# Waits of each TensorE job reordered: bank first, weights next, newest data last

## The chip, the cores and the metric

The kernel runs on all eight cores of one Trainium2 chip. Every core does the same program on its own 256 of 2,048 rows, and no core talks to another. The time is the device time of the slowest core in microseconds (us). TensorE (PE; its weight loads are a row of their own, PEld), VectorE (DVE), ScalarE (ACT), GpSimd (POOL) and SyncE (SP) each run their own list of instructions in order and meet only at semaphores.

## The reference, cut to what matters

One decoder layer in float32 with three parts, each followed by a residual sum and a layer norm:

```
# 1. memory attention, 8 heads of 128, 256 memory rows
Q, K, V = layernorm(x) @ Wq.T, mn @ Wk.T, mn @ Wv.T
xi = Q
for _ in range(3):
    w  = entmax15((xi @ K.T) * beta)
    xi = w @ V
x = norm(x + xi @ Wo.T)
# 2. latent attention, 16 heads, 64 context rows per batch
scores = (x's latent queries) . (rotated context's keys)
x = norm(x + softmax(scores) @ context, through w_kc_kv and Wo)
# 3. one dense layer
x = norm(x + x @ (weight * scale).T + bias)
```

## The kernel before, in words

A core's 256 rows are two tiles of 128. Each tile has an attention thread, named 0 and 1 (part 1 up to `xi`), and a later thread, named t and u (the output projection of part 1, then parts 2 and 3). A thread p prepares what both tiles share: keys k, queries q, values v, and products of weights called n, m, a, b and kv_t. A thread f checks that the entmax solver converged. The string of letters `TURNS` fixes by hand in which order each engine takes the next job of each thread; jobs of one engine never overtake one another.

A job of TensorE is one function branch: it waits on some semaphores, issues its matmuls into a bank of PSUM (the eight accumulators' memory, eight banks), and raises a semaphore. Three kinds of wait stand ahead of the matmuls. `bank_free(bank, ...)` (from L914 on) waits until whoever used that bank last has been read out; it looks up the last user in the dictionary `used`, and by its kind waits at L919 (prep), L925 (project, project_lat, dense), L927 (scores_lat), L929 (contexts), L933 (turn_x, queries, turn_probs, turn_dense), L935 (scores), L937 (turn) or L939 (xi). `emptied_of(pe, kind, i)` (L385) waits for a prepared weight to have been copied to SBUF. The third kind waits for the newest data: `lat_there` (what ACT or DVE copied out of the job before), `row_step`, `row_pool`. Each such `wait_ge` is an instruction of its own on TensorE; in three attention jobs the newest data is waited for by the first matmul itself (`_wait_ge` on the instruction).

The banks: scores take 0 to 3 in turn, turns and xi 4 and 5 in turn, tile t's later jobs 6 and 7, tile u's 0 and 1 (`LATENT_BANKS`). In the later threads the jobs of one tile follow each other through the same two banks: turn_x, queries 0 and 1, scores_lat, turn_probs 0 and 1, contexts, project_lat, turn_dense, dense. At the end of the run TensorE's order is: scores_lat of t, turn_x of u, queries 0 and 1 of u, turn_probs 0 and 1 of t, scores_lat of u, contexts and project_lat of t, turn_probs 0 and 1 and contexts of u, turn_worst of f, project_lat of u, turn_dense and dense of t, turn_dense and dense of u. Early on, at s = 0, the xi jobs of tile 0 follow its four turns, so xi 0 and 1 take over banks from turns 2 and 3, and xi 2 and 3 from xi 0 and 1; tile 1's four scores take over banks 0 to 3 from tile 0's.

Lines of matmuls in the rows: scores L953, turn L961, xi L973, project L990, turn_x L998, queries L1007, scores_lat L1019, turn_probs L1028, contexts L1039, project_lat L1049, turn_dense L1055, dense L1062. Lines of copies out of PSUM: turn_x L590, queries half 1 L771, probs_out half 0 L601 (ACT) and half 1 L790 (DVE), contexts_out half 0 L604 (ACT), xi_t L582 (ACT). The softmax's last product is L855 (POOL, half 0) and L786 (DVE, half 1).

Of the kernel before, what the change touches and what calls it, by code (L numbers as in the profile page):

```python
# [50 lines left out]
LATENT_BANKS = ((6, 7), (0, 1))  # L51
# [205 lines left out]
def decoder_kernel(nc, ins, out):  # L257
    with ExitStack() as ctx:
# [128 lines left out]
        def programs(plan, w):  # L387
# [522 lines left out]
            def pe_program(pe):  # L910
# [31 lines left out]
                def attend(j, what):  # L942
                    stage, s, e, k = what
                    heads = (2 * k, 2 * k + 1)
                    bank = slots[str(j), what]
                    if stage == "scores":
                        if s == 0 and plan.fast:
                            emptied_of(pe, "k", k)
                            emptied_of(pe, "q", k)
                        bank_free(bank, str(j), what)  # L950
                        for h in heads:
# [5 lines left out]
                    elif stage == "turn":  # L957
# [7 lines left out]
                        ins_.then_inc(w.weights_turned[j], 1)  # L965
                    elif stage == "xi":
                        if plan.fast and s == 0:
                            for i in range(2):
                                emptied_of(pe, "v", 2 * (k // 2) + i)
                        bank_free(bank, str(j), what)  # L970
                        for h in heads:
# [7 lines left out]
                def later(c, what):  # L979
                    stage, s, e, q = what  # L980
                    j = "tu".index(c)
                    one, two = LATENT_BANKS[j]
                    if stage == "project":
# [8 lines left out]
                        if q < PAIRS - 1:  # L992
                            return
                    elif stage == "turn_x":
                        pe.wait_ge(w.row_step[j], ROW["norm", 0, 0])
                        bank_free(one, c, what)
                        for t in range(CT):
                            ins_ = transpose(chunks(j)[:, t, :], row[:, j, P * t:P * (t + 1)], ident)  # L998
                    elif stage == "queries":
                        pe.wait_ge(*lat_there(j, "x_out"))  # L1000
                        if plan.fast:
                            for i in range(4):
                                emptied_of(pe, "a", i)
                        bank_free(LATENT_BANKS[j][q], c, what)
                        for g in range(4 * q, 4 * q + 4):
                            for t in range(CT):
                                ins_ = matmul(chunks(j)[:, g, :], latent_q[:, t, P * g:P * (g + 1)], row_t[:, j, t, :],  # L1007
                                              start=(t == 0), stop=(t == CT - 1))
                    elif stage == "scores_lat":
                        for half in range(2):  # L1010
                            pe.wait_ge(*lat_there(j, "queries_out", half))
                        if plan.fast:
                            emptied_of(pe, "kv_t", 0)
                        bank_free(one, c, what)
                        bank_free(two, c, what)
                        for g in range(CHUNKS):
                            for odd, b in ((0, 0), (1, 1), (0, 1), (1, 0)):
                                head, at = (slice(XD * n, XD * (n + 1)) for n in (odd, b))
                                ins_ = matmul(banks[at, LATENT_BANKS[j][odd], XD * g:XD * (g + 1)], lat_q_t[j][head, g, at],  # L1019
                                              kv_diag_t[head, j, b, head], start=True, stop=True)  # L1020
                    elif stage == "turn_probs":
                        if q:
                            pe.wait_ge(w.row_step[j], ROW["normalise", 0, q])
                        else:
                            pe.wait_ge(w.row_pool[j], POOLED["normalise", 0, q])
                        bank_free(LATENT_BANKS[j][q], c, what)
                        for g in range(4 * q, 4 * q + 4):
                            ins_ = transpose(chunks(j)[:, g, :], probs[j][:, 2 * g:2 * g + 2, :].rearrange("p h l -> p (h l)"),  # L1028
                                             ident)
                    elif stage == "contexts":  # L1030
                        for half in range(2):
                            pe.wait_ge(*lat_there(j, "probs_out", half))
                        bank_free(one, c, what)
                        bank_free(two, c, what)
                        for b in range(2):
                            at = slice(XD * b, XD * (b + 1))
                            for odd, side in ((0, 0), (1, 1), (0, 1), (1, 0)):
                                head, to = (slice(XD * n, XD * (n + 1)) for n in (odd, side))
                                ins_ = matmul(chunks(j)[to, 4 * odd:4 * odd + 4, at], kv_diag[head, j, b, head],  # L1039
                                              probs_t[j][head, 4 * side:4 * side + 4, at], start=True, stop=True)  # L1040
                    elif stage == "project_lat":
                        if plan.fast:
                            for i in range(4):
                                emptied_of(pe, "b", i)
                        bank_free(one, c, what)
                        for g in range(CHUNKS):
                            if g % 4 == 0:
                                pe.wait_ge(*lat_there(j, "contexts_out", g // 4))
                            ins_ = matmul(banks[:, one, 0:HID], lat_c_t[j][:, g, :], latent_o[:, g, :], start=(g == 0),  # L1049
                                          stop=(g == CHUNKS - 1))  # L1050
                    elif stage == "turn_dense":
                        pe.wait_ge(w.row_step[j], ROW["norm", 1, 0])
                        bank_free(one, c, what)
                        for t in range(CT):
                            ins_ = transpose(chunks(j)[:, t, :], row[:, j, P * t:P * (t + 1)], ident)  # L1055
                    elif stage == "dense":
                        pe.wait_ge(*lat_there(j, "dense_in"))
                        if plan.fast:
                            pe.wait_ge(ffn_ready, CT)
                        bank_free(two, c, what)  # L1060
                        for t in range(CT):
                            ins_ = matmul(banks[:, two, 0:HID], row_t[:, j, t, :], ffn_wt[:, t, :], start=(t == 0),  # L1062
                                          stop=(t == CT - 1))
# [200 lines left out]
```

## Time and profile before

| what | value |
|---|---|
| median of 3 runs | 188.43 us (188.23 to 189.04) |
| profiled execution: span of the slowest core (core 3) | 186.9 us |
| spans of the eight cores | 183.4 to 186.9 us |
| PE, PEld busy on core 3 | 147.7 us (79%), 126.1 us (67%) |
| DVE, ACT, POOL busy on core 3 | 132.6 us (71%), 97.3 us (52%), 15.7 us (8%) |
| the profiled execution's mean granted TensorE clock, core 3 | 0.865 |

The span runs from the first to the last instruction; of the profiled execution this span is its own time that the profile gives, and the median of the three runs is 1.5 us above it. Waits on a semaphore are not counted as busy. In the chain of waits, the stretch named "issue" ahead of a TensorE piece is the time from the end of the instruction that released it to its own start.

### The profile page before, as it was taken

How to read it: one execution, taken by the hardware profiler on the slowest of the kernel's cores; microseconds unless marked ns; L12 is line 12 of the kernel's file. 1: busy time of each engine (PE TensorE's matmuls, PEld its weight loads, DVE VectorE, ACT ScalarE, POOL GpSimd, SP SyncE). 2: the span in 40 equal slices, each digit the busy share in tenths (PEclk: the TensorE clock that was granted, in tenths of full speed). 3: DMA queues.
4: the chain of work that ended last, by engine and by line, in shares of the span. 5: the costliest groups of instructions: out<-in, count | busy, mean ns of one | idle time of the engine just before them, and what ended most of it. 6: DMA issues, size and time to landing. Idle time of an engine off the chain costs nothing.

```text
span 186.9 us, 3161 instructions; the slowest of 8 cores (183.4 to 186.9 us)
## 1 busy us (share of the span) xinstructions
PE 147.7 (79%) x995; PEld 126.1 (67%) x995; DVE 132.6 (71%) x437; ACT 97.3 (52%) x226; POOL 15.7 (8%) x50
## 2 busy tenths in 40 slices
PE   0299999527789896998989998999999397968420
PEld 0178867326678896977868997979898295846210
DVE  1504369999989699999788899998302867861750
ACT  3440227795885949685858948896511223210000
POOL 2000017000000300000000000000100120210510
PEclk9999999955599999558999995589999969987955
DMA  4899999460000001416000000000000000000001
GB/s 96 149 394 311 318 311 219 140 188 0 0 0 4 0 5 25 144 44 181 0 5 0 2 4 0 0 0 4 0 2 4 0 0 4 0 0 0 5 21 48
DMA packets 3269, 12.26 MB, mean 66 GB/s; under 512 B 368, under 2 KB 1136, under 8 KB 2416
## 3 DMA queue, kind: packets, MB, share of 16 engines
q1 hardware_dynamic: 3248, 12.00, 22.4%
q8 instruction: 11, 0.18, 0.4%
q14 instruction: 10, 0.08, 0.2%
HBM read 11.74 MB, written 0.26 MB: 64 GB/s over the span
## 4 chain that ended last, share of the span: by engine, by line
PE 57%; DVE 21%; ACT 11%; issue 5%; DMA 2%; POOL 1%; SPq 0%; ACTq 0%; DVEq 0%
PE banks L973 8%; PE banks L1129 8%; DVE moments L675 7%; PE banks L961 6%; PE banks L953 5%; PE banks L1049 5%; PE banks L1007 5%; DVE top L643 4%; PE banks L1092 4%; PE banks L990 4%; ACT resid L562 3%; ACT resid L569 3%; PE banks L1085 2%; DMA x<-x_dram 2%; ACT weights_t L578 2%
## 5 line engine op out<-in xcount | busy, mean ns | idle before, releaser
L675 DVE BATCH_NORM_STATS2 moments<-resid 128x6 f32<-128x512 f32 x72 | 47.6, 695 | 4.8 <-ACT resid L569 2.1
L569 ACT ACTIVATE resid<-resid,neg_u 128x256 f32<-128x256 f32 x84 | 35.5, 497 | 9.5 <-DVE neg_u L709 5.9
L973 PE MATMUL banks<-weights_t,v 128*128 128x128 f32 x192 | 24.1, 279 | 1.9 <-ACT weights_t L578 1.2
L973 PEld LDWEIGHTS banks<-weights_t,v 128*128 128x128 f32 x192 | 22.7, 191 | 3.5 <-ACT weights_t L578 2.2
L562 ACT ACTIVATE resid<-banks,neg_low 128x256 f32<-128x256 f32 x48 | 18.4, 483 | 6.0 <-DVE neg_low L661 6.0
L643 DVE MAX8 top<-banks 128x8 f32<-128x256 f32 x48 | 18.0, 419 | 2.6 <-PE banks L953 2.3
L961 PE MATMUL banks<-consts,resid 128*128 128x128 f32 x96 | 16.5, 322 | 3.5 <-DVE resid L667 2.9
L961 PEld LDWEIGHTS banks<-consts,resid 128*128 128x128 f32 x96 | 13.4, 169 | 6.9 <-DVE resid L667 4.3
L667 DVE TENSOR_SCALAR resid<-resid,neg_u 128x256 f32<-128x256 f32 x60 | 17.5, 346 | 0.2
L578 ACT ACTIVATE weights_t<-banks 128x512 f32<-128x512 f32 x24 | 13.7, 600 | 7.5 <-PE banks L961 7.4
L1129 PE MATMUL banks<-wk,xwq 128*128 128x64 f32 x64 | 14.1, 422 | 2.7 <-ACT wk L440 2.7
L1129 PEld LDWEIGHTS banks<-wk,xwq 128*128 128x128 f32 x64 | 13.8, 332 | 2.9 <-issue 2.9
L953 PE MATMUL banks<-k_t,xi_t 128*128 128x256 f32 x64 | 14.9, 381 | 0.0
L953 PEld LDWEIGHTS banks<-k_t,xi_t 128*128 128x128 f32 x64 | 11.7, 190 | 1.7 <-issue 0.4
L1111 PE MATMUL banks<-wkr,wqr 64*96 64x64 f32 x64 | 7.9, 307 | 5.2 <-ACT latent_o L440 5.2
L1111 PEld LDWEIGHTS banks<-wkr,wqr 64*96 64x96 f32 x64 | 7.5, 218 | 6.0 <-issue 6.0
L582 ACT ACTIVATE xi_t<-banks 128x256 f32<-128x256 f32 x24 | 9.1, 382 | 4.1 <-PE banks L973 4.1
L1049 PE MATMUL banks<-latent_o,resid 128*128 128x256 f32 x32 | 9.1, 447 | 1.7 <-ACT resid L604 1.7
L1007 PE MATMUL banks<-row_t,latent_q 128*128 128x128 f32 x64 | 9.2, 313 | 1.1 <-ACT row_t L590 1.1
L1007 PEld LDWEIGHTS banks<-row_t,latent_q 128*128 128x128 f32 x64 | 9.0, 227 | 1.4 <-issue 1.3
L840 POOL TENSOR_TENSOR span<-top,neg_low 128x8 f32<-128x8 f32 x6 | 1.2, 208 | 100.0 <-DVE neg_low L661 100.0
L1049 PEld LDWEIGHTS banks<-latent_o,resid 128*128 128x128 f32 x32 | 7.1, 226 | 3.5 <-issue 2.3
(120 smaller groups left out, 205.4 us busy)
## 6 DMA issues: line engine op xcount, KB each, us to landing
xwo<-xwo_dram SPq DMA_DIRECT2D x2, 1024.0 KB, 10.2
xwq<-xwq_dram SPq DMA_DIRECT2D x2, 1024.0 KB, 15.1
kcq<-kcq_dram SPq DMA_DIRECT2D x2, 768.0 KB, 13.5
wo<-wo_dram SPq DMA_DIRECT2D x1, 1024.0 KB, 11.7
wq<-wq_dram SPq DMA_DIRECT2D x1, 768.0 KB, 9.7
wqr<-wqr_dram SPq DMA_DIRECT2D x1, 768.0 KB, 15.6
wv<-wv_dram SPq DMA_DIRECT2D x1, 512.0 KB, 10.5
kckv<-kckv_dram SPq DMA_DIRECT2D x1, 512.0 KB, 15.2
```

The lines of the kernel that those rows point to most:

```text
L562: ins_ = nc.scalar.activation(by_head(resid0, j)[:, h, :], bank[:, h % 2, :], ACT.Relu, bias=neg_low[:, j, h:h + 1])._wait_ge(w.bound_step ...
L569: ins_ = nc.scalar.activation(by_head(resid, j)[:, h, :], by_head(resid0, j)[:, h, :], ACT.Relu, bias=neg_u[:, j, h:h + 1])._wait_ge(w.sol ...
L578: nc.scalar.activation(weights_t[:, j, 2 * k:2 * k + 2, :], halves(slots[str(j), ("turn", s, 0, k)]), ACT.Square)._wait_ge(w.weights_turne ...
L643: ins_ = nc.vector.max(top[:, j, h, :], bank[:, h % 2, :])._wait_ge(w.scores_ready[j], pair_count(s, k))
L667: ins_ = nc.vector.tensor_scalar(by_head(resid, j)[:, h, :], by_head(resid0, j)[:, h, :], neg_u[:, j, h:h + 1], 0.0, ALU.add, ALU.max)._wa ...
L675: ins_ = nc.vector.bn_stats(moments[:, j, 2 * k:2 * k + 2, :].rearrange("p h m -> p (h m)"), r.rearrange("p h n -> p n h"))._wait_ge(there ...
L953: ins_ = matmul(halves(bank)[:, h % 2, :], query, k_t[:, h, :], start=True, stop=True)
L961: ins_ = transpose(quarters(bank)[:, 2 * (h % 2) + t, :], by_head(resid, j)[:, h, P * t:P * (t + 1)], ident)
L973: ins_ = matmul(quarters(bank)[:, h % 2, :], v[:, t, P * h:P * (h + 1)], weights_t[:, j, h, P * t:P * (t + 1)], start=(t == 0), stop=(t == ...
L1007: ins_ = matmul(chunks(j)[:, g, :], latent_q[:, t, P * g:P * (g + 1)], row_t[:, j, t, :], start=(t == 0), stop=(t == CT - 1))
L1049: ins_ = matmul(banks[:, one, 0:HID], lat_c_t[j][:, g, :], latent_o[:, g, :], start=(g == 0), stop=(g == CHUNKS - 1))
L1129: ins_ = matmul(bank[:, at:at + XD], xwq[:, h % XHALF, P * c:P * (c + 1)], m_sb[:, h, :], start=True, stop=True)
```

## The change

In the branches of TensorE's program, lines are moved; the matmuls, their order, and the orders of the other engines stay. `bank_free` goes first, `emptied_of` (or another old weight) next, the wait for the newest data last. Where the newest data is waited for by the matmul itself, only the two others change places. In `queries` the four `emptied_of` waits are now made for the first half (q = 0) alone.

```diff
 # scores
+                        bank_free(bank, str(j), what)
                         if s == 0 and plan.fast:
                             emptied_of(pe, "k", k)
                             emptied_of(pe, "q", k)
-                        bank_free(bank, str(j), what)
 # xi
+                        bank_free(bank, str(j), what)
                         if plan.fast and s == 0:
                             for i in range(2):
                                 emptied_of(pe, "v", 2 * (k // 2) + i)
-                        bank_free(bank, str(j), what)
 # turn_x
-                        pe.wait_ge(w.row_step[j], ROW["norm", 0, 0])
                         bank_free(one, c, what)
+                        pe.wait_ge(w.row_step[j], ROW["norm", 0, 0])
 # queries
-                        pe.wait_ge(*lat_there(j, "x_out"))
-                        if plan.fast:
+                        bank_free(LATENT_BANKS[j][q], c, what)
+                        if plan.fast and not q:
                             for i in range(4):
                                 emptied_of(pe, "a", i)
-                        bank_free(LATENT_BANKS[j][q], c, what)
+                        pe.wait_ge(*lat_there(j, "x_out"))
 # scores_lat
+                        bank_free(one, c, what)
+                        bank_free(two, c, what)
+                        if plan.fast:
+                            emptied_of(pe, "kv_t", 0)
                         for half in range(2):
                             pe.wait_ge(*lat_there(j, "queries_out", half))
-                        if plan.fast:
-                            emptied_of(pe, "kv_t", 0)
-                        bank_free(one, c, what)
-                        bank_free(two, c, what)
 # turn_probs
+                        bank_free(LATENT_BANKS[j][q], c, what)
                         if q:
                             pe.wait_ge(w.row_step[j], ROW["normalise", 0, q])
                         else:
                             pe.wait_ge(w.row_pool[j], POOLED["normalise", 0, q])
-                        bank_free(LATENT_BANKS[j][q], c, what)
 # contexts
+                        bank_free(one, c, what)
+                        bank_free(two, c, what)
                         for half in range(2):
                             pe.wait_ge(*lat_there(j, "probs_out", half))
-                        bank_free(one, c, what)
-                        bank_free(two, c, what)
 # project_lat
+                        bank_free(one, c, what)
                         if plan.fast:
                             for i in range(4):
                                 emptied_of(pe, "b", i)
-                        bank_free(one, c, what)
                         for g in range(CHUNKS):
                             if g % 4 == 0:
                                 pe.wait_ge(*lat_there(j, "contexts_out", g // 4))
 # turn_dense
-                        pe.wait_ge(w.row_step[j], ROW["norm", 1, 0])
                         bank_free(one, c, what)
+                        pe.wait_ge(w.row_step[j], ROW["norm", 1, 0])
 # dense
-                        pe.wait_ge(*lat_there(j, "dense_in"))
+                        bank_free(two, c, what)
                         if plan.fast:
                             pe.wait_ge(ffn_ready, CT)
-                        bank_free(two, c, what)
+                        pe.wait_ge(*lat_there(j, "dense_in"))
```

## Rows read from the trace of the kernel before

**Rows 1.** Spans and granted clock of the cores (span, mean clock).
```profile
core 3: 186.9 us, clock 0.865
...
core 5: 183.5 us, clock 0.866
```
**Rows 2.** The page, part 4: shares of the span on the chain, by engine.
```profile
PE 57%; DVE 21%; ACT 11%; issue 5%; DMA 2%; POOL 1%; SPq 0%; ACTq 0%; DVEq 0%
```
**Rows 3.** Chain of waits, 142 to 187 us (start us, us, what).
```profile
147.31 0.25 issue
...
148.39 0.66 issue
149.06 5.44 PE banks L1007 x32
...
158.60 0.30 issue
158.89 3.69 PE banks L1049 x16
...
166.54 0.24 issue
166.78 5.39 PE banks L1049 x16
...
175.60 0.24 issue
...
176.68 0.35 issue
177.03 1.85 PE banks L1062 x4
```
**Rows 4.** Chain of waits, 49 to 75 us.
```profile
54.06 0.14 issue
54.20 2.19 PE banks L973 x16
...
63.74 0.28 ACT xi_t L582 x2
```
**Rows 5.** Waits by line, windows 164.9:166 and 166:167 (duration ns min/median/max, first to last start).
```profile
L385 PEldq EVENT_SEMAPHORE  x4: 51/51/51, 165.2 to 165.5; - x4
...
L929 PEldq EVENT_SEMAPHORE  x1: 51/51/51, 166.6 to 166.6; - x1
...
L1048 PEldq EVENT_SEMAPHORE  x2: 51/51/51, 166.7 to 166.8; - x2
```
**Rows 6.** Timeline, 28 to 31 us (start us, us, engine, line, operation [idle before]).
```profile
28.45 2.75 PE L953 MATMUL banks<-k_t,q_t 128*128 128x256 f32 x12
...
29.69 0.75 DVE L643 MAX8 top<-banks 128x8 f32<-128x256 f32 x2
```
**Rows 7.** Timeline, 61.5 to 66.5 us.
```profile
61.94 2.02 PE L973 MATMUL banks<-weights_t,v 128*128 128x128 f32 x16 [0.34 <-ACT weights_t L578]
...
63.60 0.79 ACT L582 ACTIVATE xi_t<-banks 128x256 f32<-128x256 f32 x2
```
**Rows 8.** Timeline, 136 to 187 us.
```profile
154.22 0.91 PEld L1028 LDWEIGHTS banks<-consts,resid 128*128 128x128 f32 x8
...
158.86 3.32 PEld L1049 LDWEIGHTS banks<-latent_o,resid 128*128 128x128 f32 x16 [1.39 <-issue]
...
161.22 1.04 POOL L855 TENSOR_TENSOR resid<-resid,row_inv 128x512 f32<-128x512 f32 x1 [9.33 <-DVE row_inv L783]
...
162.49 0.97 PEld L1028 LDWEIGHTS banks<-consts,resid 128*128 128x128 f32 x8 [0.30 <-issue]
```
**Rows 9.** Stretches of core 3: length, busy by engine, then granted clock, DMA.
```profile
74.86:85.10 10.24, 10.12 (x46) 8.90 (x47) 10.17 (x43) 7.06 (x18) 0.00 (x0) 0.50 0.41 110
...
167.02:170.43 3.41, 3.41 (x9) 2.68 (x9) 0.37 (x1) 0.00 (x0) 0.00 (x0) 0.50 0.00 0
```
**Rows 10.** The same view of core 5.
```profile
167.00:170.00 3.00, 2.89 (x15) 2.29 (x13) 0.22 (x1) 0.08 (x1) 0.00 (x0) 1.00 0.00 0
```

More of the change, by code:

```diff
@@ L1041, in later @@
                     elif stage == "project_lat":
+                        bank_free(one, c, what)
                         if plan.fast:
@@ L1044, in later @@
                                 emptied_of(pe, "b", i)
-                        bank_free(one, c, what)
                         for g in range(CHUNKS):
@@ L1051, in later @@
                     elif stage == "turn_dense":
+                        bank_free(one, c, what)
                         pe.wait_ge(w.row_step[j], ROW["norm", 1, 0])
-                        bank_free(one, c, what)
                         for t in range(CT):
```

## The prediction

> **What bounds the kernel now.** I read the cores first [rows 1]: spans differ by 3.4 us at almost the same mean clock, so one slow core sets the time, and core 3 is the one to read. The chain by engine comes next [rows 2]: over half of it is PE, and 5% is "issue", time in which the next instruction already has its data but has not begun. The change can only touch that part, so the third view is the chain piece by piece over the end of the run [rows 3]. There the reader is to look at the "issue" ahead of each TensorE piece and to set it beside the code, counting the wait instructions that stand behind the one that was released last. The xi job waits for its bank last of all and pays 0.14 us [rows 4]. turn_x of u (at 147.31) waits for the norm and then for its bank, one wait behind: 0.25. dense (L1062) has two behind: 0.35. queries (L1007) has five: 0.66 [rows 3]. So each standalone wait that is still to be passed after the release costs (0.66 - 0.14) / 5 = 0.104 us, although it is satisfied. A wait passed earlier costs nothing: project_lat of u passes its four L385 waits at 165.2 to 165.5, while it has to stand until 166.6 for its bank [rows 5].
>
> So the question in each job is which wait is released last, and the answer is not always the one named "newest data". **The bank's reader can be the producer of that data.** In the later threads successive jobs of a tile use the same two banks, and `bank_free` waits for the copy that emptied them; where that copy also makes the next job's input, both waits have the same semaphore and value. Whichever comes first then stands until the release, and everything after it is paid.
>
> **The change part by part**, on the chain of core 3, at 0.104 us a wait.
>
> turn_x of u, turn_dense of u: the bank's reader is the residual sum, well before the norm. One wait goes from behind to ahead: 2 x 0.104 = -0.21. dense of u: bank two was emptied by contexts_out, long before; both others go ahead: -0.21. The same jobs of t, and turn_probs, run behind other TensorE work, where the waits are passed meanwhile: 0.
>
> queries: bank one's last user is turn_x, whose reader is x_out, which is also the data. Before: x_out, four old, bank. After: bank (standing for x_out), four old, x_out. Five behind both times: 0. The four waits dropped for q = 1 run beside the 16 products of q = 0: 0, or -0.42 if they did hold PE up, against which the unbroken piece of 32 products speaks [rows 3]. scores_lat and contexts: the banks' readers are queries_out and probs_out, the data itself; three and two behind both times: 0.
>
> project_lat: bank one's last user is contexts, its reader contexts_out half 0, the data. Before, the four weights come first, the bank then stands, one wait is behind: 0.24 for u, 0.30 for t [rows 3]. After, the bank stands first and four weights and the data wait follow: five behind, as in queries, 0.66. That is +4 x 0.104 = +0.42 for each tile. For u it is all on the chain: +0.42. For t part of it is swallowed by the next job: the weight loads of L1049 end at 158.86 + 3.32 = 162.18, while turn_probs of u could load only at 162.49, since its softmax product on POOL came at 161.22 + 1.04 = 162.26 [rows 8]. Moved by 0.42, L1049's loads end at 162.60, the eight transposes follow at about 162.63 and take 0.91, as those of t did [rows 8]: end 163.54 against 162.49 + 0.97 = 163.46. So +0.08 is left.
>
> scores at s = 0 (tile 1): the bank is read out by ACT late, while k and q are long there; two waits get behind it: +0.21 on the first pair. Twelve products in 2.75 us end their first pair near 28.45 + 0.16 + 2.59 / 3 = 29.47, with 0.16 for the tail of a product; DVE takes it up at 29.69, after other work [rows 6]. Delayed it ends at 29.68, and later pairs have more room: 0, with +0.21 as the upper end if DVE has less slack than that.
>
> xi at s = 0: two v waits get behind the bank in eight jobs. Tile 0's xi 2 stands on the chain, for the copy of xi 0: its 0.14 [rows 4] becomes 0.35: +0.21. Its xi 0 and 1 end before ACT, busy with the solver, takes them up: 0. Tile 1's xi 0 and 1 end at 61.94 + 2.02 = 63.96, and ACT copies the second of them from about 64.00 (two copies in 0.79 us from 63.60) [rows 7]; those copies are on the chain [rows 4]. There is no slack, so another +0.21; if ACT has a little, less.
>
> **The sum**: -0.21 - 0.21 + 0.42 + 0.08 + 0.21 + 0.21 = +0.50 us on a span of 186.9. The span is 1.5 us under the median of the runs; that stretch holds none of these jobs, so the sum goes on the median: 188.9.
>
> The clock gives some of it back. From 74.86 to 85.10 and from 167.02 to 170.43 the granted clock is 0.50 [rows 9], its lower level (1.2 of 2.4 GHz). If these stretches stay where they are, work that starts later spends less time in them. project_lat of u at full clock takes 3.69 us (that of t); that of u takes 5.39 [rows 3], being inside the second stretch. Beginning 0.8 later, it loses half of 0.8 - 0.24 us of slow clock fewer: -0.28. At 85.10 the same would save at most half of 0.42. How much of it holds depends on where these stretches lie in the changed run, which I cannot foresee; I take 0.1 off in all. Forecast: 188.8 us, +0.2%.
>
> The price of a wait bounds the sum. Its own row shows 51 ns [rows 5]; the dearest single step is 0.30 - 0.14 = 0.16, at L1049 of t [rows 3]. Between them the net of +0.50 would be +0.25 to +0.77. The nearest rows are the four gaps that lie on one line, so I stay with 0.104. The Trainium skill (Advanced Engine Details and Errata, Network/Comms) gives 50 to 100 ns for reading a semaphore from a sequencer; by its lower end the sum, as an estimate, is +0.24, by its upper end +0.48. The rows here lie at or just over the upper end.
>
> **Rivals.**
>
> *The words hold.* If the banks in question are free before the data, nothing old stays behind a release. Then turn_x, turn_dense and dense gain 0.42 as above, queries of u gains 5 x 0.104 = 0.52, scores_lat of u 0.31, contexts of u 0.21, project_lat 2 x 0.10: -1.66, time 186.8. For it: 0.66 us ahead of L1007 is a large gap, plainly made of waits. Against it: the reader that `bank_free` looks up is, by name, the producer of the data. 5%.
>
> *Only the gains show.* What is added early is hidden by ACT and DVE, and project_lat's added 0.42 of u falls into the slow stretch and is mostly paid back by it: -0.42 + 0.08 + 0.14 = -0.2, time 188.2; with both early terms hidden and no payback at all +0.08. For it: the slack at 64.0 is read to 0.04 us. Against it: xi 2 at 54.06 stands openly on the chain. 13%, still within 0.5%.
>
> *The clock takes a further stretch (the slower side).* The gaps ahead of both project_lat grow by 0.42 us each, between 157 and 167, where PE already pauses often. If core 3 is granted the lower clock in one more stretch like that of 167.02 to 170.43, the price is that of the two project_lat: 5.39 - 3.69 = 1.70 us. With the sum: 188.8 + 1.7 = 190.5. It decides from the point where the slowest core shows, in the view by stretches between 153 and 177 us, more than one such stretch at 0.50. For it: core 5, with the same program, keeps 1.00 where core 3 falls to 0.50 [rows 9, 10], so the grant hangs on little. Against it: the slowest core already is one of those that lost a stretch, and a later start can as well shift work out of a slow stretch. 20%. The Trainium skill (TensorE: Matmul & The Clock Gate, "HAM oscillation") says that pauses between groups of matmuls bring the lower clock back; by that rule more pause is never a help, which is this rival's direction.
>
> **How the numbers follow.** The forecast, +0.1 to +0.9 (all terms paid, project_lat of t in full: 0.42 more than 0.08, makes +0.84), holds 62%: its own range is 188.4 to 189.3. About 0.5%, or 0.94 us, is what a measurement of this kernel can tell from no change; the three runs before already differ by 0.8. So the forecast and "only the gains" fall within it. The range takes in "only the gains" with the runs' own spread of some 0.3 below it (187.9), and reaches up into the clock's case to 190.3, leaving out its upper half and "the words hold". Slower by over 0.5%: the clock's 20%, plus 2% for a forecast with every term at its upper bound. Faster by over 0.5%: "the words hold" and 2% for a clock stretch that is lost on the slowest core, 7%. The same: 71%.
>
> **What would show each step.** In the profile after: "issue" of about 0.14 ahead of turn_x and turn_dense of u and 0.14 ahead of dense of u; still 0.66 ahead of queries of u and about 0.35 ahead of contexts of u; 0.66 ahead of both project_lat. L385's waits of project_lat are passed right after L929, not before. Early, 0.35 in place of 0.14 ahead of xi 2 of tile 0. turn_probs of u begins its loads right behind L1049's, without the 0.30 idle. Wrong it would be if the gap ahead of project_lat stayed near 0.24 (then a wait's place is no cost there), if queries fell to 0.14 (then the bank is free earlier than I read), or if the granted clock of the slowest core changed by a whole stretch, which outweighs all of these terms.

## The result, and the profile after

The changed kernel takes 190.31 us, the median of 20 runs (189.31 to 191.58); the kernel before takes 188.28 (20 runs, 186.23 to 190.76). The ratio is 1.0148, 95% interval 1.012 to 1.0176. This ratio, and every ratio and mean span below, leaves out executions in the slower state that the chip falls into at times whatever the kernel, while the medians take all, so it is not their quotient. The change makes the kernel slower, by 2.0 us in the medians and 2.8 by the ratio, and the time lies just above the top of the predicted range.

The cores of the kernel after (span, mean granted clock), as in [rows 1]:

```profile
core 2: 189.0 us, clock 0.851
...
core 5: 184.1 us, clock 0.891
```

The slowest core is at 0.851, where [rows 1] had 0.865. Part 4 of the page, the counterpart of [rows 2]:

```profile
PE 59%; DVE 25%; ACT 5%; issue 5%; DMA 2%; POOL 1%; SPq 0%; ACTq 0%; DVEq 0%
```

The "issue" that the change could touch has the same 5%. PE grew from 57 to 59%, though the kernel has not one matmul more; DVE's and ACT's shares together stayed near a third (32 and 30%), as the chain only moved from one to the other. The chain of waits of core 2 after, the counterpart of [rows 3]:

```profile
148.78 0.14 issue
...
149.76 0.67 issue
150.43 6.67 PE banks L1007 x32
...
157.97 0.35 issue
...
161.23 0.67 issue
161.90 3.69 PE banks L1049 x16
165.59 0.89 PE banks L1028 x8
...
167.20 0.35 issue
...
169.31 0.67 issue
169.97 5.39 PE banks L1049 x16
...
178.80 0.14 issue
...
179.77 0.14 issue
179.91 1.65 PE banks L1062 x4
```

Read the gaps first. turn_x of u went from 0.25 to 0.14, turn_dense from 0.24 to 0.14, dense from 0.35 to 0.14. queries stayed at 0.66 to 0.67. Both project_lat rose, from 0.30 and 0.24 to 0.67. Then read the pieces: L1007, the same 32 products, went from 5.44 to 6.67. The view by stretches shows why (length; busy PE, PEld, DVE, ACT, POOL; granted clock, DMA share, GB/s):

```profile
149.60:156.40 6.80, 5.97 (x28) 6.01 (x29) 4.18 (x8) 2.01 (x4) 1.04 (x1) 0.50 0.00 0
156.50:170.00 13.50, 9.61 (x136) 7.52 (x134) 10.42 (x24) 3.54 (x6) 1.59 (x2) 1.00 0.00 1
170.10:173.50 3.40, 3.40 (x9) 2.66 (x10) 0.07 (x1) 0.00 (x0) 0.00 (x0) 0.50 0.00 0
```

The lower level (0.50, that is 1.2 of 2.4 GHz) holds over the whole of queries of u. On core 3 before, the same job got the mixture that gives 5.44 us:

```profile
149.06:154.50 5.44, 5.44 (x34) 5.44 (x35) 3.25 (x7) 1.45 (x3) 1.04 (x1) 0.69 0.00 0
```

The stretch near 170 is the one of [rows 9]. So the slowest core did not gain a stretch; it got a longer one.

Setting the slowest core after (2) beside the slowest before (3), job by job, gives the account. "Sum" is how much later core 2 has got to the point named, "step" what was added since the line above; the last column is the same step between the middle cores (medians over the eight cores of each kernel).

```
up to                                   sum     step    step, middle core
values' products before tile 1's scores -0.17   -0.17   -0.48
scores at s=0 of tile 1                 +0.21   +0.38   +0.38
tile 0's turns, before its xi           +0.04   -0.17   -0.17
behind tile 0's xi                      +0.57   +0.53   +0.41
start of tile 1's xi                    +0.78   +0.21   +0.21
later scores, at 92 us                  +1.22   +0.44   +0.27
scores_lat of t, 145 us                 +1.48   +0.26   -0.14
queries of u                            +1.37   -0.11   -0.06
turn_probs of t, right behind queries   +2.60   +1.23   +0.71
project_lat of t                        +3.00   +0.40   +0.42
contexts of u                           +2.77   -0.23   -0.30
project_lat of u                        +3.19   +0.42   +0.43
last dense of u                         +2.88   -0.31   +0.26
end of the span                         +2.06   -0.82   +0.27
```

The first line is the start, which differs by some tenths from profile to profile. The steps of 0.38, 0.53, 0.21, 0.40 and 0.42 stand where waits were added; of the 0.53 some 0.1 is clock, as core 2 is at the lower level until 54.0, and the middle core has 0.41. At 92 us core 2 has left a low stretch that is longer than that of [rows 9], 13.7 us in place of 10.2 (74.5 to 88.2). 1.23, and on the middle core 0.71, are the clock in queries. On the middle core the stretch near 167 to 170 adds 0.57 more, between project_lat of u and the job behind it: 7 of 8 cores have that stretch, before 4 of 8. (Of the -0.82 at the end 0.2 is the last products, 1.65 us in place of 1.85, and 0.6 the time from DVE's last row to the end of the span, 4.4 us in place of 5.0; the middle core does not show it.)

One early step is larger than its waits. TensorE's loads for tile 1's first pair of scores, in the timeline, before (core 3) and after (core 2); the bracket is the idle before:

```profile
28.34 2.46 PEld L953 LDWEIGHTS banks<-k_t,q_t 128*128 128x128 f32 x12 [0.56 <-issue]
```

```profile
28.56 2.46 PEld L953 LDWEIGHTS banks<-k_t,q_t 128*128 128x128 f32 x12 [0.94 <-issue]
```

0.94 - 0.56 = 0.38, where two waits at 0.106 make 0.21. The next line of the table gives 0.17 of it back.

The waits of project_lat of t after, by line, the counterpart of [rows 5] (duration, first to last start):

```profile
L929 PEldq EVENT_SEMAPHORE  x1: 51/51/51, 161.3 to 161.3; - x1
...
L385 PEldq EVENT_SEMAPHORE  x4: 51/51/51, 161.4 to 161.7; - x4
```

The four L385 now stand behind L929's release, at 161.37, 161.47, 161.58 and 161.69: one every 0.106 us, though each records 51 ns.

### The profile page after: what moved, and what is told of

Same layout as the page of the kernel before. It is cut to its first block, busy times and chain, and to the rows that moved or that the text cites. A ratio compares the mean times of both kernels' runs of the same rounds, so it can differ in the third digit from the quotient of the medians.

```text
span 189.0 us, 3153 instructions; the slowest of 8 cores (184.1 to 189.0 us)
## 1 busy us (share of the span) xinstructions
PE 150.7 (80%) x995; PEld 128.9 (68%) x995; DVE 132.9 (70%) x437; ACT 97.3 (51%) x226; POOL 15.7 (8%) x50
## 4 chain that ended last, share of the span: by engine, by line
PE 59%; DVE 25%; ACT 5%; issue 5%; DMA 2%; POOL 1%; SPq 0%; ACTq 0%; DVEq 0%
PE banks L973 11%; DVE moments L675 9%; PE banks L961 9%; PE banks L953 6%; PE banks L1007 5%; PE banks L1049 5%; DVE top L643 4%; PE banks L1092 4%; PE banks L1129 4%; PE banks L990 4%; PE banks L1085 2%; DMA x<-x_dram 2%; DVE resid L667 2%; ACT resid L569 2%; PE banks L1111 2%
## 5 line engine op out<-in xcount | busy, mean ns | idle before, releaser
L973 PE MATMUL banks<-weights_t,v 128*128 128x128 f32 x192 | 25.3, 288 | 0.9 <-ACT weights_t L578 0.6
L973 PEld LDWEIGHTS banks<-weights_t,v 128*128 128x128 f32 x192 | 24.0, 201 | 2.7 <-ACT weights_t L578 2.1
L961 PE MATMUL banks<-consts,resid 128*128 128x128 f32 x96 | 18.2, 350 | 3.7 <-DVE resid L667 3.4
L961 PEld LDWEIGHTS banks<-consts,resid 128*128 128x128 f32 x96 | 14.4, 180 | 7.4 <-DVE resid L667 4.9
L1129 PE MATMUL banks<-wk,xwq 128*128 128x64 f32 x64 | 13.2, 403 | 2.7 <-ACT wk L440 2.7
L1129 PEld LDWEIGHTS banks<-wk,xwq 128*128 128x128 f32 x64 | 12.9, 313 | 2.9 <-issue 2.9
L1007 PE MATMUL banks<-row_t,latent_q 128*128 128x128 f32 x64 | 10.4, 340 | 1.1 <-ACT row_t L590 1.1
L1007 PEld LDWEIGHTS banks<-row_t,latent_q 128*128 128x128 f32 x64 | 10.2, 254 | 1.4 <-issue 1.3
L1049 PE MATMUL banks<-latent_o,resid 128*128 128x256 f32 x32 | 9.1, 447 | 2.5 <-ACT resid L604 2.5
L1049 PEld LDWEIGHTS banks<-latent_o,resid 128*128 128x128 f32 x32 | 7.1, 226 | 4.3 <-issue 3.0
## 6 DMA issues: line engine op xcount, KB each, us to landing
wo<-wo_dram SPq DMA_DIRECT2D x1, 1024.0 KB, 13.7
```

Of the source, the lines that this page charges most:

```text
L961: ins_ = transpose(quarters(bank)[:, 2 * (h % 2) + t, :], by_head(resid, j)[:, h, P * t:P * (t + 1)], ident)
L973: ins_ = matmul(quarters(bank)[:, h % 2, :], v[:, t, P * h:P * (h + 1)], weights_t[:, j, h, P * t:P * (t + 1)], start=(t == 0), stop=(t == ...
L1129: ins_ = matmul(bank[:, at:at + XD], xwq[:, h % XHALF, P * c:P * (c + 1)], m_sb[:, h, :], start=True, stop=True)
```

## The experiments

The question was which part makes the 2 us: the waits by themselves, or the granted clock; and if the clock, which part of the change moves it. Four readings run through all ten: the ratio to the kernel before on the same chip (188.29, 187.33 and 188.22 us on the three chips used); the mean span over all eight cores against before on that chip, which doesn't hang on one unlucky core; the time at the lower clock per core ("low"), against before in the same runs; and, in the profile, how many cores have queries of u long (6.05 to 6.56 us, counted to the start of the job behind it, 0.16 less than the piece of the chain), middle (5.06 to 5.28) or undisturbed (3.65), and how many have the stretch near 167. "Low" is an estimate from each run's spans and mean granted clocks, 2 x (1 - clock) x span, as if every reduced clock were 0.50. For the change itself the spans of before on its chip are not on record, so its two numbers are ranges against the three chips.

The last two columns are one execution of each kernel, and cores change places from execution to execution: that of "all but project_lat" had the lowest mean clock of its twelve runs, that of "old weights first" is the slowest of its six (187.87 us), that of "xi of tile 0 alone" lies 1.9 us above its median.

```
kernel                       us      ratio [95%]              mean span     low           queries l/m/u  near 167
before                     188.28   1                            0             0            1/5/2        4
after                      190.31   1.0148 [1.012, 1.0176]     +2.5 to +3.3  +4.4 to +5.5  6/2/0        7
all but project_lat        188.82   1.0036 [0.9999, 1.0073]    +1.1          +2.9          8/0/0        0
all but scores and xi      188.75   1.004  [1.0, 1.0079]       +0.2          -0.3          1/4/3        2
scores and xi alone        189.19   1.0059 [1.0026, 1.0093]    +1.8          +2.4          4/4/0        4
old weights first          185.87   0.9888 [0.9829, 0.9948]    -2.1          -0.4          2/0/6        0
project_lat alone          188.57   1.0019 [0.9968, 1.0071]    +0.5          -0.1          0/4/4        2
xi of tile 0 alone         187.75   1.002  [0.9985, 1.0056]    +1.2          +2.5          3/4/1        3
xi, v waits twice          190.07   1.0163 [1.0096, 1.023]     +2.5          +3.7          7/0/1        3
old weights first, early   185.61   0.9917 [0.988, 0.9953]     -1.0          +0.5          0/7/1        0
after, seven waits late    190.63   1.0157 [1.0099, 1.0216]    +1.4          -0.9          0/3/5        1
before, seven waits late   189.68   1.0086 [1.0044, 1.0127]    +1.8          +2.1          1/5/2        4
```

(In the row "old weights first" three cores fall to the lower level only behind project_lat of u, in the tail.)

### All but project_lat

Everything of the change but project_lat, which keeps its old order.

```diff
 # project_lat, against after
-                        bank_free(one, c, what)
                         if plan.fast:
                             for i in range(4):
                                 emptied_of(pe, "b", i)
+                        bank_free(one, c, what)
```

> The changed kernel with project_lat's waits put back in their old order (four weights, then the bank). Waits theory: only the price of 0.106 us for each wait behind a release counts; 0.42 + 0.14 us go and the kernel lands at the time of before, +0.0 us (ratio 1.000). Early-clock theory: the added waits of the early xi jobs also change where TensorE is granted its lower clock late in the run (6.8 us instead of 3.4 us around queries of u); then this kernel keeps +1.0 us or more over before (ratio 1.005 to 1.010). Late-clock theory: the longer pauses ahead of project_lat cost a stretch of low clock; then this kernel is at before, and the whole difference of the changed kernel (+1.5 to +2.8 us) goes.

Measured: 188.82 us, 1.5 below after. The chain of core 3:

```profile
150.15 6.67 PE banks L1007 x32
...
160.94 0.24 issue
161.19 3.69 PE banks L1049 x16
...
168.78 0.24 issue
169.02 3.71 PE banks L1049 x16
```

In this execution queries are as long as after's, on all eight cores; but the gaps ahead of project_lat are 0.24 again, and project_lat of u runs at full clock on all eight, 3.71 in place of 5.39. Against before the middle core loses 1.44 us in queries here and gets 0.94 back at project_lat of u: long queries alone do not make the 2 us. So project_lat's new order costs 2 x 0.43 of waits, of which some 0.6 stays on the path, and with queries long it brings the stretch near 167. It does not lengthen queries.

### All but scores and xi

```diff
 # scores and xi, against after
-                            bank_free(bank, str(j), what)
                             ... the old weights' waits ...
+                            bank_free(bank, str(j), what)
```

> The changed kernel with the scores and xi jobs put back in their old order; the late jobs stay changed. Waits theory: +0.5 - 0.42 = +0.1 us over before (ratio 1.000). Early-clock theory: the stretch at queries of u is as in before, so at most +0.3 us (ratio 1.000 to 1.002). Late-clock theory: +1.5 us or more (ratio 1.008 and up).

Measured: 188.75 us, one core with long queries in place of six, and no more time at the lower clock than before. The early part is what lengthens queries, 90 us later.

### Scores and xi alone

The converse, on the kernel before.

```diff
 # scores and xi, against before
+                        bank_free(bank, str(j), what)
                         ... the old weights' waits ...
-                        bank_free(bank, str(j), what)
```

> The kernel before with only the scores and xi jobs in the new order. Waits theory: +0.4 us (ratio 1.002). Early-clock theory: +1.0 to +2.0 us (ratio 1.005 to 1.011), with a low clock of 6.8 us instead of 3.4 us around queries of u on most cores. Late-clock theory: +0.4 us (ratio 1.002).

Measured: 189.19 us, mean span +1.8, four cores with long queries. The chain of its core 0:

```profile
148.72 0.66 issue
149.38 6.41 PE banks L1007 x32
...
160.13 3.69 PE banks L1049 x16
...
168.07 5.39 PE banks L1049 x16
```

Here nothing of the later threads is changed: queries have their old 0.66 and still 6.41 us. Two of the four cores with long queries, this one among them, also have the stretch near 167, though project_lat has its old 0.24; so its new order is not the only way there. The waits themselves show as +0.76 on the middle core by the start of tile 1's xi; the rest of the +1.8 fits the 2.4 us more at the lower clock, of which at half the clock up to 1.2 are lost. The two halves add up to 1.0%, 0.6% for this one and 0.4% for the one above, where the change has 1.5%; the intervals do not rule out that they add up.

### Old weights first

The order that the prediction's reading calls for: old weights first; a bank only where its reader is not the producer of the data (else its wait says the same thing twice); the data last. Attention is left as before.

```diff
 # against before
+                def taken(bank, c, what):
+                    used[bank] = c, what
 # queries
-                        pe.wait_ge(*lat_there(j, "x_out"))
-                        if plan.fast:
-                            for i in range(4):
-                                emptied_of(pe, "a", i)
-                        bank_free(LATENT_BANKS[j][q], c, what)
+                        if q:
+                            bank_free(two, c, what)
+                        else:
+                            taken(one, c, what)
+                            if plan.fast:
+                                for i in range(4):
+                                    emptied_of(pe, "a", i)
+                            pe.wait_ge(*lat_there(j, "x_out"))
 # scores_lat, contexts: taken() for both banks, then kv_t, the data last
 # project_lat: the four "b" waits, taken(), then the data
 # turn_x, turn_probs, turn_dense, dense: as in the change
```

> The order by what is released last: old weights first, then the bank only where its reader is not the producer of the data, the data last; the attention jobs as in the kernel before. On the chain of the end 5 waits go from behind a release in queries of u, 3 in scores_lat, 2 in contexts, 1 in each project_lat, 1 each in turn_x and turn_dense, 2 in dense. Waits theory: -0.52 - 0.32 - 0.21 - 0.11 - 0.11 - 0.11 - 0.21 = -1.6 us (ratio 0.9915). Clock theories: the same plus or minus one stretch of lower clock of 3.4 us in the tail, worth up to 1.7 us on the cores that gain or lose it (ratio 0.983 to 1.000).

Measured: 185.87 us, ratio 0.9888 (0.9829 to 0.9948): faster than both kernels. The chain of its core 0 (queries are L1014 here, project_lat L1056):

```profile
148.16 0.14 issue
148.30 3.81 PE banks L1014 x32
...
161.71 0.14 issue
...
163.60 0.14 issue
163.74 3.71 PE banks L1056 x16
```

Every gap that was 0.24 to 0.66 is 0.14. The waits alone were expected to be worth some 1.6 us; 2.4 came in the medians, 2.1 in the ratio and in the mean span. Whether the difference is real is not shown: the interval reaches from 1.0 to 3.2 us, and over the runs the time at the lower clock fell by 0.4 us only, though six cores of the profile have undisturbed queries. That the order "old, then newest" pays is shown by the gaps and the time.

### project_lat alone

```diff
 # project_lat, against before
+                        bank_free(one, c, what)
                         if plan.fast:
                             for i in range(4):
                                 emptied_of(pe, "b", i)
-                        bank_free(one, c, what)
```

> The kernel before with project_lat's waits alone in the new order: the bank ahead of the four weights. Waits theory: 0.42 us for u and 0.08 to 0.14 us for t, +0.5 us (ratio 1.003). Clock theory: the longer pauses ahead of project_lat bring the low stretch near 167 us on more cores than the four of eight of before; +1.0 to +2.0 us (ratio 1.005 to 1.011).

Measured: 188.57 us, ratio 1.0019 (0.9968 to 1.0071), mean span +0.5: that is its waits, and the time at the lower clock is that of before. No core has long queries, and the stretch near 167 comes on two cores, on four before. Without the early part, project_lat's pauses bring no further stretch. (Cores 2 and 3 of this profile have a third granted clock, 0.81, in much of 164 to 177 us, and core 2's project_lat of u takes 4.47 us at it; none of the other profiles shows it.)

### xi of tile 0 alone

```diff
 # xi, against before
+                        if j == 0:
+                            bank_free(bank, str(j), what)
                         ... the v waits ...
-                        bank_free(bank, str(j), what)
+                        if j:
+                            bank_free(bank, str(j), what)
```

> The kernel before with the new order in the xi jobs of tile 0 alone (its xi 2 stands on the chain near 54 us). Waits theory: +0.2 us (ratio 1.001). Clock theory: half of the early delay also moves some cores into a low stretch of 6.8 us at queries of u; the mean span of the cores rises by 0.5 us or more, the time by +0.4 to +0.9 us (ratio 1.002 to 1.005).

Measured: 187.75 us, ratio 1.002 (0.9985 to 1.0056), mean span +1.2. Behind tile 0's xi the middle core has lost 0.36 us, all that this kernel adds. The mean span moves by three times that, the time at the lower clock by 2.5 us, and three cores have long queries. A dose of 0.36 us moves some cores; the time of the slowest core is not clear of noise.

### xi, with the v waits twice

```diff
 # xi, against before, bank first
-                            for i in range(2):
+                            for i in (0, 1, 0, 1):
                                 emptied_of(pe, "v", 2 * (k // 2) + i)
```

> The kernel before with the xi jobs in the new order and the two v waits made twice, so four satisfied waits behind the bank instead of two. Waits theory: twice the early term, +0.85 us (ratio 1.0045). Clock theory, if every further delay adds low clock: +1.8 us or more (ratio 1.010); if what counts is where the late jobs fall against the clock's own stretches, it can also come out below the single delay (+0.9 us).

Measured: 190.07 us, ratio 1.0163, mean span +2.5, seven cores with long queries. The waits show as +0.87 us behind tile 0's xi and +0.42 at tile 1's, 1.29 in all. This kernel has nothing of the change's later part, and by the ratio it loses as much as the whole change.

### Old weights first, with the early part

```diff
 # scores and xi, against "old weights first"
+                        bank_free(bank, str(j), what)
                         ... the old weights' waits ...
-                        bank_free(bank, str(j), what)
```

> The kernel with old weights first (185.9 us) with the early scores and xi jobs in the new order of the changed kernel. Waits theory: +0.42 us on 185.9, so 186.3 us (ratio to before 0.9895). Clock theory: +0.9 us or more as in the early part alone, 186.8 us or more (ratio 0.992 and up).

Measured: 185.61 us, ratio 0.9917 (0.988 to 0.9953). In us it lies below both expectations, but the kernel before is faster on this chip too (187.33); by the ratio neither is ruled out. The early part costs about 1.1 us of mean span here too (-1.0 against -2.1), but none of the cores has long queries: seven have the middle length and none the stretch near 167. In the time of the slowest core no loss is shown, as the two intervals overlap. In the mean span the early part was a loss in each of the three pairs that differ by it.

### After, with seven satisfied waits late

The granted clocks of all cores, side by side, gave a theory of place. In every core the granted clock rises for the last time ahead of the end part between 121 and 126 us. Counted from there, the start of turn_x of u says how long queries will be. The table has all 80 cores of the ten kernels other than the two with old weights first (16 of them, from the last two kernels, came after the theory and fall into the same bands). Of the 16 cores of the two left out, where queries begin 0.5 us sooner behind turn_x, six do not fit: four at 23.3 to 23.4 took 5.06 to 5.10 us, two at 24.6 and 24.8 took 3.65. The bands hold for one order of the later jobs only.

```
turn_x of u starts after the rise   cores   queries of u
22.6 to 22.8 us                       8     5.09 to 5.18
23.2 to 23.9                         31     6.05 to 6.51
24.1 to 24.5                         18     3.65
24.6 to 25.6                         23     5.27 to 5.28
```

After has six cores in the second band, all but project_lat eight, seven of the double; before has one. More delay is therefore not always worse: 0.74 us more should carry cores from the second band into the third. Seven waits that are long satisfied are put ahead of one turn job of tile 1 near 131 us, behind the rise.

```diff
 # turn, against after
                         bank_free(bank, str(j), what)
+                        if plan.fast and (j, s, k) == (1, 2, 2):
+                            for _ in range(7):
+                                emptied_of(pe, "v", 0)
```

> The changed kernel with seven more satisfied waits behind the bank of one turn of tile 1 (s = 2, pair 2), on the chain near 131 us. Waits theory: +0.74 us over the changed kernel, 191.0 us (ratio to before 1.015 to 1.020). Place theory (what the clock grants queries of u hangs on how long after its last rise turn_x of u begins; in eighty cores seen so far 23.2 to 23.9 us after it brings 6.8 us of low clock, 24.1 to 24.5 us none): the six of eight cores that began at 23.2 to 23.65 move to 23.95 to 24.4, their queries of u fall from 6.4 to 3.65 us, and the kernel gets faster in spite of the waits: 187.5 to 189 us, mean span of the cores 1.5 us or more under that of the changed kernel (186.7).

Measured: 190.63 us, ratio 1.0157: the time is after's, not the 187.5 to 189 expected. By cores it did what the theory says. No core has long queries; five started turn_x at 24.1 to 24.5 and took 3.65 us (3.81 in the chain). The mean span is 185.5 us, where 185.2 or less was expected; after's is 186.7, with 0.74 us less of waits and 5.4 us more at the lower clock. (The two ran on different chips, and the mean span of before differs by up to 0.8 us between chips.) Core 0, by stretches (queries; the middle; project_lat of u):

```profile
151.30:155.10 3.80, 3.75 (x33) 3.79 (x34) 3.41 (x7) 1.61 (x3) 1.04 (x1) 1.00 0.00 0
156.00:167.00 11.00, 8.13 (x122) 6.23 (x121) 8.78 (x20) 2.84 (x6) 1.49 (x2) 1.00 0.01 1
167.00:176.00 9.00, 5.42 (x24) 4.12 (x24) 4.88 (x18) 0.99 (x3) 2.07 (x4) 1.00 0.01 3
```

Full clock in all three. But core 2 landed at 25.0, in the fourth band, with the stretch near 167 as well, and it alone sets the time: 188.7 us, where six of the other seven lie at 183.1 to 185.1. A mean is moved by where most cores land, the time by where the worst one does.

### Before, with seven satisfied waits late

```diff
 # turn, against before: the same four lines
+                        if plan.fast and (j, s, k) == (1, 2, 2):
+                            for _ in range(7):
+                                emptied_of(pe, "v", 0)
```

> The kernel before with the same seven waits at the same place. Waits theory: +0.74 us, ratio 1.004. Place theory: cores that began turn_x of u at 22.7 us after the rise move to 23.4 (6.8 us of low clock, +1.2 more), those at 24.3 move to 25.0 (3.4 us of low clock and a stretch near 167, +3 more), those at 24.7 to 25.0 move to 25.4 to 25.7, beyond what was seen; slower by 0.7 us or more, mean span up by 1 us or more.

Measured: 189.68 us, ratio 1.0086, mean span +1.8. The seven waits show as 0.74 us of later start (from -0.1 to +0.63 on the middle core). In this profile the slowest core, 1, has low stretches of the same lengths as before's core 3: of its +1.6 us some 0.8 is the waits, and another 0.8 was there already at 26 us. Four cores are in the fourth band with the stretch near 167, as in before, so the profile does not show the shift that was expected; the runs show 2.1 us more per core at the lower clock. It is the same edit as the one above. On before it costs more in the mean than its waits, on after the mean falls by some 1.2 us. What a pause costs is thus not its length alone.

## Why the prediction was wrong, step by step

**What held.** Bank and newest data are one semaphore in the later threads, so "bank first" puts old waits behind the release. project_lat: expected 0.66 ahead of both, measured 0.67. queries and contexts of u: expected unchanged, 0.67 and 0.35. turn_x, turn_dense, dense: expected 0.14 each, measured 0.14. One wait: 0.104 expected, 0.106 seen between successive waits. The Trainium skill (Advanced Engine Details and Errata, Network/Comms) gives 50 to 100 ns for reading a semaphore from a sequencer; the 0.106 us here lies just over its upper end. turn_probs of u did begin right behind L1049's loads; of project_lat of t's 0.42 about 0.13 was left on the middle core, where 0.08 was predicted. xi of tile 1: +0.21, as predicted. xi 2 of tile 0 starts 0.35 behind the wait for its bank, though on core 2 TensorE is still at xi 1 then, so no gap shows.

**What was mis-sized: the early terms.** "scores at s = 0 ... 0, with +0.21 as the upper end if DVE has less slack than that": the first pair began 0.38 late, more than two waits explain, and 0.22 of it was still there when tile 0's xi began. And "xi 2 ... becomes 0.35: +0.21" was +0.36 to +0.41 on the middle core, because xi 0 and 1, which the prediction put at nothing, start 0.22 late too. The early part was +0.8, not +0.42. With it the sum of waits on the path is near +0.9, not +0.50. Why the first of the two waits stood 0.28 behind the bank's is open.

**What failed: the clock.** "The clock gives some of it back ... I take 0.1 off in all." It took: with the waits at 0.9, the term of -0.1 is about +1.1 us by the medians, +1.9 by the ratio. On the slowest core queries of u lost 1.23 us, on the middle core 0.71, and project_lat of u 0.57 there. The working named two low stretches and left out one of core 3 that lies inside queries of u:

```profile
149.95:153.36 3.41, 3.41 (x19) 3.41 (x18) 2.39 (x5) 1.23 (x2) 1.04 (x1) 0.50 0.00 0
```

It assumed that low stretches stay where they are while work slides past them, and so priced a later start as less slow time. The runs show otherwise. On the slowest core this stretch lasts 6.8 us after, not 3.4. Over the runs that the ratio takes each core spends 4.4 to 5.5 us more at the lower clock after the change; the early part alone brings 2.4, its xi of tile 0 alone, a delay of 0.36 us, 2.5, and the later part without it none (-0.3). With project_lat's order on top of the early part the 2.9 of "all but project_lat" become those 4.4 to 5.5; alone it adds nothing (-0.1).

**The rival that came nearest** was that the clock takes a further stretch near 157 to 177, at 20%, for 190.5 us. Its time is the one measured and its stretch is real, on the cores with long queries: all but project_lat has it on none of eight, the change on seven. That the pauses ahead of project_lat bring it is shown as well, but only with the early part in place; project_lat alone has it on two. And its account is only part: on the slowest core that stretch was there before, with the same 5.39 us, and what core 2 lost lies in queries of u, brought about by early waits that no rival named. That its time fits is in part luck: it has the waits too small (0.5 for 0.9) and the clock, by the medians, too large (1.7 for 1.1). Its own test, more than one 0.50 stretch between 153 and 177 on the slowest core, does not tell the two kernels apart: 149.6 to 156.4 reaches in after, and 149.95 to 153.36 before. The prediction also leaned on a rule of the Trainium skill (TensorE: Matmul & The Clock Gate, "HAM oscillation"), that pauses between groups of matmuls bring the lower clock back, and took from it that more pause is never a help. Here seven more waits raised the mean granted clock over the runs from 0.861 to 0.874 and cut the mean span by some 1.2 us, though not the time of the slowest core: the measurement decides, and more pause can bring a higher clock.

**What stays open.** Where the stretches fall is shown against the last rise; why the early part changes where a core stands to that rise is not, nor why the same program stands differently on different cores. The bands are read from these profiles and fail on six of the 16 cores with old weights first; the last two kernels alone were run to test them, and the time of the slowest core was missed once with them.

## What to carry to other kernels

Put a wait that is long satisfied ahead of the one that is released last, and look up whether "the bank" and "the data" are the same semaphore: if they are, the bank's wait is a duplicate, and putting it first makes every old wait behind it a cost of about 0.1 us. Here the order old weights, then data, without the duplicates, gives 185.87 us against 188.28. A sum of such small terms is only worth what the clock leaves of it: where the profile shows the granted clock falling in different places on different cores, look at all cores, and give a forecast of a few tenths a range of a whole stretch on both sides.

## What the runs showed of the hardware that was not expected

- A satisfied wait costs 0.106 us in a row of waits, twice the 51 ns that its own row shows.
- The same 32 products took 3.65, 5.27 or some 6.4 us, in the ten kernels by where they stood to the last rise of the granted clock, and not in order of lateness: 0.2 us later could mean 2.4 us less or 1.6 more.
- Delays of 0.4 to 1.3 us between 28 and 62 us changed the clock of a job at 149 us, added 2.4 to 3.7 us per core at the lower clock, and moved the mean span by two to three times the delay.
